# The feed-forward block of chunk 0 begins within the first stage's last chunk, in one program without a barrier

### Which function is being tuned?

```python
x = x + rwkv(layernorm(x))      # sigmoid(r) * wkv(decay, first, k, v), then @ W_out
x = x + ffn(layernorm(x))       # (silu(h @ lut[gate_idx].T) * (h @ lut[up_idx].T)) @ lut[down_idx].T
x = x + mamba(layernorm(x))     # in_proj, conv of 4 taps, 16 states per channel, gate, out_proj
x = x + ffn(layernorm(x))
# rwkv runs on sequences of 256 rows, mamba on sequences of 512
```

### What does the change do?

The two blocks become one. Every engine's program of the first stage is now a function (`first_sync`, `first_tensor` and so on) that the second stage's program calls, with hooks that issue parts of chunk 0's feed-forward block inside the last step. The statistics and the root come before or after step 14's work, the norm, the transposes and the first silu and gating inside step 15. The late product of chunk 14 goes between the third and the fourth pass of the gate and up products, that of chunk 15 behind the down products. The buffers that the feed-forward block needs (`XM`, `nrm`, `nT`) get space of their own, and `hT`, the second stage's weights and the PSUM tensors are laid out so that they overlap only with what is done by then. The loads of the second stage's parameters start in the last step, except for `wo`, which is loaded after the first stage's last store. Set-up of the second stage (`hc`, `xext`, `A`) moves behind that store.

```diff
--- before.py
+++ after.py
@@ -97,6 +97,9 @@
         nmr = buf(ctx, "nmr", [TT])
+        XM = buf(ctx, "XM", [TT, H])
+        nrm = buf(ctx, "nrm", [TT, H])
+        nT = buf(ctx, "nT", [KH, CH])
...
@@ -120,16 +124,20 @@
             wr = buf(pa, "wr", [KH, 3 * H])
+            X = [buf(pa, f"X{s}", [TT, H]) for s in range(2)]
+            xn = buf(pa, "xn", [TT, H])
+            xnT = [buf(pa, f"xnT{s}", [KH, CH]) for s in range(2)]
+            ix = [buf(pa, f"ix{s}", [DEC], I32) for s in range(2)]
+            low = [buf(pa, f"low{s}", [DROW, DCOL + 1], I32) for s in range(2)]
+            bit = [buf(pa, f"bit{b}", [DROW, DCOL + 1], I32) for b in range(1, 4)]
+            nA = [buf(pa, f"nA{s}", [DEC]) for s in range(2)]
             wo1 = buf(pa, "wo1", [KH, H])
...
             lutD = buf(pa, "lutD", [8])
-            X = [buf(pa, f"X{s}", [TT, H]) for s in range(2)]
             XR = buf(pa, "XR", [TT, H])
-            xn = buf(pa, "xn", [TT, H])
-            xnT = [buf(pa, f"xnT{s}", [KH, CH]) for s in range(2)]
             sg = [buf(pa, f"sg{s}", [KH, CH]) for s in range(2)]
@@ -144,18 +152,15 @@
             yT = buf(pa, "yT", [KH, CH])
-            ix = [buf(pa, f"ix{s}", [DEC], I32) for s in range(2)]
-            low = [buf(pa, f"low{s}", [DROW, DCOL + 1], I32) for s in range(2)]
-            bit = [buf(pa, f"bit{b}", [DROW, DCOL + 1], I32) for b in range(1, 4)]
-            nA = [buf(pa, f"nA{s}", [DEC]) for s in range(2)]
+            rvk0, rvk1 = (pa.enter_context(nc.psum_tensor(f"rvkP{u}", [P, 2, CH], F32)) for u in range(2))
+            nX, nY = (pa.enter_context(nc.psum_tensor(f"n{c}", [P, 2 * CH], F32))[:, 0:DEC] for c in "XY")
+            rvk2 = pa.enter_context(nc.psum_tensor("rvkP2", [P, 2, CH], F32))
+            nZ = pa.enter_context(nc.psum_tensor("nZ", [P, 2 * CH], F32))[:, 0:DEC]
             trP = pa.enter_context(nc.psum_tensor("trP", [P, KH, CH], F32))
-            rvkP = [pa.enter_context(nc.psum_tensor(f"rvkP{u}", [P, 2, CH], F32)) for u in range(3)]
-            nX, nY, nZ = (pa.enter_context(nc.psum_tensor(f"n{c}", [P, DEC], F32)) for c in "XYZ")
+            rvkP = [rvk0, rvk1, rvk2]
             ROWS = "p (a b) -> p a b"
...
             outP = trP[:].rearrange("p (t a) n -> p t (a n)", t=TT)
-            block = pa.enter_context(nc.Block())
-
             def steps_a(step, eng):
@@ -176,8 +181,8 @@
-            @block.sync
-            def _(sp):
+            def first_sync(sp, opening_loads):
+
                 sp.dma_start(X[0][:], x_t[0]).then_inc(x_loaded[0], 16)
...
@@ -213,6 +218,11 @@
                         store_piece(2 * c + 4, 0, more_idx)
+                    if last:
+                        sp.wait_ge(a_rvk, 6 * NC)
+                        sp.wait_ge(dec_stored[0], 16 * (NC + 1))
+                        sp.wait_ge(dec_stored[1], 16 * NC)
+                        opening_loads()
                     if back:
@@ -233,18 +243,17 @@
                 step(NC - 2, 0, False, True, False, True)
-                step(NC - 1, 1, False, False, False, True)
+                sp.dma_start(XM[:], x1_d[0]).then_inc(xm_loaded, 16)
+                step(NC - 1, 1, False, False, False, True, True)
                 for c in (NC - 2, NC - 1):
...
                 sp.wait_ge(x1_stored, 16 * NC)
-                sp.wait_ge(dec_stored[0], 16 * (NC + 1))
-                sp.wait_ge(dec_stored[1], 16 * NC)
-
-            @block.gpsimd
-            def _(pool):
+
+            def first_gpsimd(pool, opening_root):
+
                 nc.gpsimd.memset(ident[:], 0.0).then_inc(ident_zero, 1)
@@ -291,12 +300,14 @@
                         nc.gpsimd.tensor_scalar(EO[:], EK[:], -1.0, 1.0, ALU.mult, ALU.add).then_inc(a_old, 1)
+                        if not below(c, NC - 2) and front:
+                            opening_root()
...
-            @block.scalar
-            def _(act):
+            def first_scalar(act, opening_norm, opening_silu):
+
                 N_ = nc.scalar
...
@@ -360,6 +371,8 @@
                         N_.preload_act_table_set("natural_log_exp_and_others")
+                        if not front:
+                            opening_norm()
                         if front:
@@ -374,6 +387,8 @@
                         N_.activation(EK[:], qX[:, :, 1:CH + 1], ACT.Ln).then_inc(a_ln, 1)
+                        if not front:
+                            opening_silu()
                         N_.preload_act_table_set("sigmoid_and_others")
@@ -405,8 +420,8 @@
-            @block.tensor
-            def _(pe):
+            def first_tensor(pe, opening_turn):
+
                 T_ = nc.tensor
@@ -444,6 +459,9 @@
                                 product(c - 1, f + 2 if below(c, NC - 2) else NC)
+                                if not below(c, NC - 2):
+                                    pe.wait_ge(dec_ready, PIECES)
+                                    opening_turn()
                             pe.wait_ge(a_evac, least(6 * f + u - 2))
@@ -451,14 +469,16 @@
+                def late(c):
+
+                    pe.wait_ge(a_resid, c)
+                    product(c, NC)
+
                 steps_a(step, pe)
-                pe.wait_ge(a_resid, NC - 2)
-                product(NC - 2, NC)
-                pe.wait_ge(a_resid, NC - 1)
-                product(NC - 1, NC)
-
-            @block.vector
-            def _(dve):
+                return late
+
+            def first_vector(dve, opening_stats, opening_shift, opening_gate):
+
                 V = nc.vector
...
@@ -586,8 +606,12 @@
+                        if not front:
+                            opening_stats()
                         if not (isinstance(c, int) and c == 0):
                             state(c - 1)
+                        if not front:
+                            opening_shift()
                         if front:
@@ -627,6 +651,8 @@
                         V.tensor_tensor(EO[:], kk[s][:], lX[:, :, 0:CH], ALU.subtract).then_inc(a_kl, 1)
+                        if not front:
+                            opening_gate()
                         if front:
@@ -642,27 +668,22 @@
                 steps_a(step, dve)
-                resid(NC - 2)
-                state(NC - 1)
-                resid(NC - 1)
-
-
-
-
+                return state, resid
+
+
+
+
+        hT = buf(ctx, "hT", [MI, CH])
         win = buf(ctx, "win", [KH, 2 * E])
         wx = buf(ctx, "wx", [ME, R + 2 * S])
-        wdt = buf(ctx, "wdt", [E])
-        wo = buf(ctx, "wo", [ME, H])
         cw = buf(ctx, "cw", [ME, KC])
...
         A = buf(ctx, "A", [ME, S])
-        XM = buf(ctx, "XM", [TT, H])
+        wdt = buf(ctx, "wdt", [E])
         X3 = buf(ctx, "X3", [TT, H])
-        nrm = buf(ctx, "nrm", [TT, H])
-        nT = buf(ctx, "nT", [KH, CH])
-        hT = buf(ctx, "hT", [MI, CH])
+        wo = buf(ctx, "wo", [ME, H])
         U = buf(ctx, "U", [ME, CH])
...
@@ -767,14 +788,18 @@
             def _(sp):
-                sp.dma_start(XM[:], x1_d[0]).then_inc(xm_loaded, 16)
-                for t, d in ((A, a_log), (cw, conv_w), (cb, conv_b), (bdt, b_dt), (dsk, d_skip)):
-                    sp.dma_start(t[:], d).then_inc(small_loaded, 16)
-                sp.dma_start(X3[:], x1_d[1]).then_inc(x3_loaded, 16)
-                sp.dma_start(win[:], w_in.rearrange("(k p) n -> p k n", p=P)).then_inc(wts_loaded, 16)
-                sp.dma_start(wx[:], w_x.rearrange("(k p) n -> p k n", p=P)).then_inc(wts_loaded, 16)
-                sp.dma_start(wdt[:], w_dt).then_inc(wts_loaded, 16)
-                sp.dma_start(wo[:], w_o.rearrange("(k p) n -> p k n", p=P)).then_inc(wts_loaded, 16)
+                def opening_loads():
+
+                    for t, d in ((A, a_log), (cw, conv_w), (cb, conv_b), (bdt, b_dt), (dsk, d_skip)):
+                        sp.dma_start(t[:], d).then_inc(small_loaded, 16)
+                    sp.dma_start(X3[:], x1_d[1]).then_inc(x3_loaded, 16)
+                    sp.dma_start(win[:], w_in.rearrange("(k p) n -> p k n", p=P)).then_inc(wts_loaded, 16)
+                    sp.dma_start(wx[:], w_x.rearrange("(k p) n -> p k n", p=P)).then_inc(wts_loaded, 16)
+                    sp.dma_start(wdt[:], w_dt).then_inc(wts_loaded, 16)
+
+                first_sync(sp, opening_loads)
+                sp.wait_ge(small_loaded, 80)
+                sp.dma_start(wo[:], w_o.rearrange("(k p) n -> p k n", p=P)).then_inc(wo_loaded, 16)
                 def keep_x2(i, rows_):
@@ -889,8 +914,8 @@
-                for L in range(2):
-                    root(L)
+                first_gpsimd(pool, lambda: root(0))
+                root(1)
                 steps_b(step, pool)
@@ -1038,16 +1063,21 @@
-                act.wait_ge(small_loaded, 80)
-                N_.activation(A[:], A[:], ACT.Exp).then_inc(b_setup, 1)
-                norm(0, XM)
-                evac(0, SIDE_0)
-                for p in range(NP):
+                def opening_norm():
+
+                    norm(0, XM)
+                    evac(0, SIDE_0)
+
```

(59 more changed lines are left out.)

### What did one profiled run look like?

One profiled execution on the slowest core, in us unless ns is written; L12 is line 12 of the kernel. 1 busy time (PEld: TensorE's weight loads), 2 busy tenths in 40 slices (PEclk: granted clock), 3 DMA queues, 4 the chain that ended last, 5 costly groups with the idle time before them and its releaser, 6 DMA issues.

```text
span 3645.8 us, 46163 instructions
## 1 busy us (share of the span) xinstructions
PE 3261.5 (89%) x12672; PEld 2351.4 (64%) x12672; DVE 3274.3 (90%) x6015; ACT 2449.1 (67%) x4758; POOL 2452.8 (67%) x1943
## 2 busy tenths in 40 slices
PE   4888994989999999999999999999999999975738
PEld 4666662667667676767676767667676766653515
DVE  5899983199999999999999999999999999999991
ACT  4777772177777777777776768676777767765640
POOL 0344343078878696969696969796969697857570
PEclk9999997999999999999999999999999999987868
DMA  2122222211111211111111111111112120111010
GB/s 104 64 81 73 82 64 73 78 27 44 30 47 33 52 30 47 33 44 37 42 39 39 41 38 39 39 40 38 41 39 47 31 54 24 53 25 34 24 35 6
DMA packets 119376, 165.35 MB, mean 45 GB/s; under 512 B 8544, under 2 KB 84192, under 8 KB 118624
## 3 DMA queue, kind: packets, MB, share of 16 engines
q1 hardware_dynamic: 119136, 162.63, 16.1%
HBM read 128.39 MB, written 25.69 MB: 42 GB/s over the span
## 4 chain that ended last, share of the span: by engine, by line
POOL 29%; DVE 24%; issue 16%; PE 9%; ACT 3%; DVEq 1%; DMA 0%; POOLq 0%; SPq 0%; ACTq 0%
POOL dBu L865 17%; DVE D L1312 11%; POOL yacc L878 11%; PE W L1065 6%; DVE prod L1331 3%; DVE D L1334 2%; DVE U L1258 1%; DVE dBu L1292 1%; DVE U L1304 1%; PE D L1143 1%; PE D L1147 1%; PE W L1097 1%; ACT L915 1%; DVE delta L1299 1%; DVE yacc L1343 1%
## 5 line engine op out<-in xcount | busy, mean ns | idle before, releaser
L1312 DVE TENSOR_TENSOR_SCAN D<-D,hc,dBu 128x256 f32<-128x256 f32 x2048 | 1445.4, 748 | 0.0
L865 POOL TENSOR_TENSOR dBu<-U,BC 128x512 f32<-128x512 f32 x1024 | 1293.8, 1274 | 180.9 <-DMA BC<-bc_scratch 144.7
L1065 PE MATMUL W<-nT,wffn 128*128 128x256 f32 x5632 | 1234.0, 382 | 15.4 <-ACT nT L904 15.4
L1008 ACT ACTIVATE D<-delta,A 128x256 f32<-128x256 f32 x2048 | 892.8, 468 | 519.6 <-DVE yacc L1343 490.2
L1065 PEld LDWEIGHTS W<-nT,wffn 128*128 128x128 f32 x5632 | 1062.8, 189 | 193.0 <-ACT nT L904 21.4
L878 POOL TENSOR_TENSOR yacc<-yacc,prod 128x512 f32<-128x512 f32 x736 | 935.0, 1270 | 247.3 <-DVE prod L1331 245.3
L1097 PE MATMUL W<-wffn,hT 128*128 128x512 f32 (+1 forms) x1408 | 617.4, 594 | 12.1 <-DVE hT L1227 11.9
L1065 PE MATMUL W<-nT,win 128*128 128x256 f32 x2048 | 472.0, 392 | 91.8 <-ACT U L935 75.2
L1065 PEld LDWEIGHTS W<-nT,win 128*128 128x128 f32 x2048 | 400.0, 197 | 167.6 <-ACT U L935 81.2
L1331 DVE TENSOR_TENSOR prod<-D,BC 128x512 f32<-128x512 f32 x736 | 501.4, 681 | 0.0
L1097 PEld LDWEIGHTS W<-wffn,hT 128*128 128x128 f32 (+1 forms) x1408 | 262.7, 190 | 331.9 <-issue 307.8
(11 more groups left out here) (117 smaller groups left out, 3140.2 us busy)
## 6 DMA issues: line engine op xcount, KB each, us to landing
BC<-bc_scratch SPq DMA_DIRECT2D x256, 256.0 KB, 4.6
XM<-x_scratch SPq DMA_DIRECT2D x29, 512.0 KB, 4.7
X<-x_scratch SPq DMA_DIRECT2D x17, 512.0 KB, 3.6
ix<-idx SPq DMA_DIRECT2D x33, 255.0 KB, 2.9
X<-x SPq DMA_DIRECT2D x16, 512.0 KB, 3.3
XR<-x SPq DMA_DIRECT2D x16, 512.0 KB, 3.4
x_scratch<-XR SPq DMA_DIRECT2D x16, 512.0 KB, 3.7
out<-X SPq DMA_DIRECT2D x16, 512.0 KB, 2.8
```

Of the source, the lines that this page charges most:

```text
L865: nc.gpsimd.tensor_tensor(dBu[e % 4][:], U[:, 2 * j:2 * j + 2, :], BC[slot][:, 0:1, :].to_broadcast([P, 2, CH]), ALU.mult).then_inc(s_dBu, 1)
L1008: N_.activation(D[:, m, :], delta[:, m, :], ACT.Exp, scale=A[:, m, n:n + 1]).then_inc(s_dA, 1)
L1065: last = T_.matmul(dst, lhsT, rhs, start=(n == 0), stop=(n == len(terms) - 1))
L1312: V.tensor_tensor_scan(D[:, m, :], D[:, m, :], dBu[e % 4][:, m % 2, :], hc[:, n, m:m + 1], ALU.mult, ALU.add).then_inc(s_scan, 1)
```

### What were the times without the change?

| | before |
|---|---|
| median of 3 runs | 3651.24 us (3647.86 to 3652.23) |
| the profiled execution: time, span | 3647.6 us, 3645.8 us |
| busy: TensorE, VectorE, ScalarE, GpSimd | 89%, 90%, 67%, 67% of the span |
| 571 to 641 us: TensorE busy, its granted clock | 22.33 of 70 us, 0.63 |
| 641 to 709 us: TensorE busy, its granted clock | 60.76 of 68 us, 0.93 |
| 571 to 641 us: VectorE, ScalarE, GpSimd busy | 14.93, 13.01, 22.88 us |

### What did the forecast say?

TensorE was taken as bounded by waits there: from 574.2 us, 38.0 + 18.5 + 14.3 = 70.8 us, plus 3 and 1 us, starts the projection 59.8 us earlier; less 2 us, 58 us gained: 3593 us, 8 in 10 between 3586 and 3606 us.

### Faster or slower?

Run time went down by 1.7%.

The changed kernel takes 3587.8 us (median; 3583.21 to 3588.61), the kernel before 3649.55 us in the same runs: a ratio of 0.983, with a 95% interval of 0.9816 to 0.9845, or 61.75 us. The forecast was 3593 us. The profiled execution has a span of 3585.3 us against 3645.8 us.

The account below looks back on a forecast made before the run.

Parts of the forecast that it names:

- gate and up products: TensorE, from 574.2 us: 39.7 us less about 1.7 us for a first pass at a lower clock, 38.0 us.
- down products: TensorE, feed-forward block: 19.05 us less 0.5 us of overlap, 18.5 us.
- input projection: Chunk 0's first on TensorE: starts near 649 us instead of 708.8 us, 59.8 us earlier.
- late products: First stage's two late output products on TensorE: 7.1 us each after busy time instead of 10 us, 14.3 us together.
- the clock as a by-product of filled waits: TensorE's waits, old kernel with fillers: about 8 us faster; rival, clock the main part: 30 us or more, no chance given.
- the transposes that are put ahead of the last front product: TensorE, end of the first stage's front half: 3 us allowed, moving 571.2 us to 574.2 us.
- The statistics on VectorE: Statistics, with root and shift: fall mostly into gaps of VectorE and GpSimd; no size of their own.
- the slack of 1 us: Allowance of 1 us in the sum up to chunk 0's input projection.
- the next transposes with their eviction: TensorE, ahead of chunk 0's input projection: 3 us.
- losses in the chunks behind: Chunks after the opening: small losses, such as last store and weight loads in one queue; 2 us taken off.
- both waits ahead of the late products: TensorE, old kernel: about 14 to 19 us idle before each product while VectorE and GpSimd finish the recurrences.
- The strongest way to a slower kernel: New SBUF layout: 2048 VectorE scans of 748 ns costing 5% more, 72 us added, 3665 us; slower at all: 0.02.

### Why was the prediction right?

**The main cause.** The change saves 61.75 us because TensorE, which sets the end of this stretch, no longer waits in it. Between the first stage's last front product and chunk 0's input projection it had been idle for 54.9 of 138 us, in waits of 19.2, 13.6 and 13.8 us and some small ones; the changed kernel goes through the same products, and that last front product besides, in 78 us with 1.9 us idle. In both kernels the input projection and all that follows take the same time, 2937.0 us before and 2936.4 us after. The late products are the output products of the first stage's last two chunks, 14 and 15, each of which waits for its recurrence. Undone step by step: with that of chunk 14 put ahead of the feed-forward products the kernel took 3606.43 us, with both ahead of them 3625.7 us, before the change 3649.55 us, against 3587.8 us. The waits came back with them: 16.0 us in the first case, 16.0, 6.7 and 5.7 us in the second. So the interleaving of the two kinds of products gives 37.9 us, and what is left when it is taken away gives some 24 us. About 7 of these are a better order on VectorE; the other 17 or so belong to the missing barrier with its drain, the early loads and the early norm together, and no run tells these three apart.

**The sum.** The prediction laid TensorE's products of this stretch end to end and let the input projection start near 649 us; it started at 648.90 us. It took the late products at 7.1 us instead of 10 because they follow a busy TensorE; they took 7.03. It took 38.0 us for the gate and up products; they took 38.31. These terms rest on the granted clock: 0.78 on average over the stretch before, 1.00 after, that is 2.4 GHz all through. With useless products in the waits of the old kernel, and nothing else, it became 8.4 us faster, so the forecast was right to treat the clock as a by-product of filled waits: it is a small part of the 61.75 us. The Trainium skill's page "TensorE: Matmul & The Clock Gate", section "Loop structure matters more than you think", says that the loop nest decides whether products run at the full clock: back to back they do, with a long wait ahead of each they do not. This case's traces agree: the granted clock is 1.00 where products follow without a wait, and a late product that had waited for 6 to 19 us took 8.5 to 10.1 us instead of 7.03.

**What was mis-sized.** Small terms, and that they cancel to 0.1 us at the input projection is luck. The forecast allowed 3 us for the transposes that are put ahead of the last front product; that product ended at 576.2 instead of 571.2 us, so it was 5.0, and 3.53 of them are a wait for the norm. The statistics on VectorE were thought to fall mostly into a gap, but waited 5.48 us for the load of their rows, and the scans of chunk 14's recurrence behind them began 3.4 us later than before:

```profile
563.89 2.68 DVE L567 TENSOR_TENSOR_SCAN sX<-EO,sX,NV 128x256 f32<-128x256 f32 x4 [3.34 <-POOL EO L293]
```

```profile
565.22 1.28 DVE L1244 BATCH_NORM_STATS2 bnst<-XM 128x6 f32<-128x512 f32 x2 [5.48 <-DMA XM<-x_scratch]
...
567.26 2.68 DVE L587 TENSOR_TENSOR_SCAN sX<-EO,sX,NV 128x256 f32<-128x256 f32 x4
```

The first row is of the kernel before, the others of the changed one. The delay cost TensorE nothing, since the product of chunk 14 now stands behind other products that fill the time. The 2 us too few ahead of the last front product, and 0.4 too few for the down products, were made up by the slack of 1 us and by the next transposes with their eviction and the late products, which took 0.8 and 0.6 us less than forecast.

Further, 2 us were taken off for losses in the chunks behind; there were none. One store did take 9.0 us to land while the next stage's weights were being loaded, against 2.7 to 3.9 us elsewhere, but the residual that needed the rows loaded behind it was still released by its product. The forecast missed the measured 3587.8 us by 5.2 us: the 2 us for losses; 1.7 us because it subtracts from 3651.24 us, where the kernel before took 3649.55 us beside the changed one; and a rest of 1.5 us, about as much as the two medians, 61.75 us apart, differ from the two profiled spans, 60.5 us apart.

**What it passed over.** The forecast put both waits ahead of the late products down to recurrences, whose time had to be filled. Half of the second, 13.6 us, was an order of VectorE's work: the last recurrence stood behind a residual that waits for TensorE. With that one line moved, the old kernel became 7.3 us faster, and the wait was 6.4 us. The change moves it too, and the forecast counted it as filling; the sum comes out the same since the wait is gone either way.

**The other side.** The strongest way to a slower kernel was said to be the new layout of the buffers, by slower scans on VectorE. With the layout alone the kernel took 3649.43 us against 3649.39 (0.9991 to 1.001). The profile's mean of a scan fell from 748 to 736 ns, but kernels with the old layout show 736 to 737 ns as well: a difference between two profiles, not an effect of the change.

### What carries over to other kernels?

Where two stages meet, lay the bounding engine's work of both end to end and see what it waits for: if the next stage has independent work and space can be found for its buffers, the waits can be filled with it, and the sum of the durations at the full clock is then a good forecast of the new start; here it was right to 0.1 us, though two errors of some 2 us cancelled in it. Take the durations from rows in which the engine was busy beforehand, not from those behind a wait. Before work is moved into a wait, look whether the wait comes from the order on another engine; here one moved line halved it, from 13.6 to 6.4 us.

### What did the runs show of the hardware?

In this kernel one `matmul` of float32 operands is two matrix instructions in the trace. 60 useless products of 128x256 put into a wait gave 120 instructions and 27.85 us, 0.46 us for each product, at a mean granted clock of 0.94; 50 of them gave 100 instructions and 21.75 us, 0.435 us each, at 1.00.

Whether a short wait costs the clock differed between two traces. The output product of chunk 13 stands behind a wait of 3.4 us in the kernel before, and in the same kernel with useless products, which come only later. It took 7.11 us at a granted clock of 1.00 in the first trace and 9.87 us at 0.72 in the second:

```profile
560.62 7.11 PE L429 MATMUL trP<-wo,yT 128*128 128x512 f32 x16 [3.42 <-issue]
```

```profile
561.22 9.87 PE L429 MATMUL trP<-wo,yT 128*128 128x512 f32 x16 [3.40 <-issue]
```

One issue on the queue for transfers took far longer than the others. In the changed kernel, with loads of 4096 and 640 KB just issued, the next issue took 9.15 us, where the small loads ahead of them took some 0.4 us each, so that a store of 512 KB went out only at 590.29 us. It landed 9.0 us later.

```profile
579.51 1.49 SPq L797 DMA_DIRECT2D wx<-w_x  x1
581.04 9.15 SPq L798 DMA_DIRECT2D wdt<-w_dt  x1
590.29 0.64 SPq L229 DMA_DIRECT2D x_scratch<-XR  x1
```

In the kernel before, one issue behind loads of 4096, 640 and 512 KB took 9.99 us. That the loads still outstanding hold the issue up is likely, but no run tests it. In the changed kernel no compute engine waited for that store.
